# Gated linear attention with a top-2 expert layer on one core: score levels of up to 16 tokens moved from 32x32 tiles in blocks of 32 tokens to 64x64 tiles in blocks of 64

## The chip, the cores and the metric

The kernel runs on one core of a Trainium2 chip. The metric is the device time of one execution in microseconds (us), lower is better; a comparison of two kernels is made of several runs of each on the same chip. The engines that matter here are PE (TensorE: matmuls, and with them the loads of weights), DVE (VectorE), ACT (ScalarE) and POOL (GpSimd). Each runs its own list of instructions in the order in which it is written, and they meet through semaphores: an instruction raises a counter when it is done, another engine waits until the counter has a value.

## The reference, cut to what matters

```python
# x: (8, 1024, 128); 8 heads of 64
xn = layernorm(layernorm(x)) * gamma + beta
q, k, v = heads(xn @ Wq), heads(xn @ Wk), heads(xn @ Wv)
alpha = sigmoid(heads(xn @ Wa + ba))            # a gate for each token and key channel
k = k / max(norm(k), 1e-12)

def step(S, inp):                               # over the 1024 tokens
    q_t, k_t, v_t, a_t = inp
    S = a_t[..., None] * S + k_t[..., None] * v_t[..., None, :]
    return S, einsum('bhji,bhj->bhi', S, q_t)
...
x = x + layernorm(out @ Wo + layernorm(x))
x = x + layernorm(moe(layernorm(x)))            # 8 experts, top 2, and a shared expert
```

## The kernel before, in words

The program has two stages. The attention stage takes 16 groups of 512 tokens (`NG` = 16, half a sequence each); the expert stage (`moe_block`) follows and is not touched.

The recurrence over tokens is computed in chunks of 128 tokens. Inside a chunk the output needs the scores of each query against all earlier keys, with the gates between them multiplied in. The kernel builds these scores in eight **levels** `l` of sizes `SIZE[l]` = 0, 1, 2, 4, 8, 16, 32, 64. Level 0 is the diagonal. At level `l` the tokens are cut in blocks of twice the size `sz`; the second half of a block (queries) meets the first half (keys). Before the next level DVE multiplies queries and keys by gate products, so that they carry the decay to their block's edge. So the levels of one group are a chain: scores, update, scores, update.

A group has 8 heads, as 4 pairs of heads (a pair fills the 128 partitions, 64 for each head). The pairs go through the levels in two halves `c` = 0 and 1, in turn: step 2l is level `l` of half 0, step 2l+1 is level `l` of half 1. One pass over the 16 steps is called a **phase** here. Besides the levels each step holds **items** of other work, by the table `PLAN`: projections (`q`, `k`, `a` for the next group; `n`, `v` for this one), transposes (`t`, `r`, `x`), `kv` products, outputs (`w`, `f`, `o`) and routing logits (`l`). All engines walk the same steps, so the order on each engine is fixed by the table.

What belongs to a level, with the lines of the profile:
- `level` on PE, L436: for levels 0 to 5 the 128 tokens of a chunk are cut in four blocks of 32 (`SMALL`). For each of 2 pairs, 4 chunks, 4 blocks and 2 heads there is one matmul with 32 keys as weights and 32 queries (level 0) or 16 (levels 1 to 5: only the second halves) as columns: 64 matmuls in a half level. The result goes to `L` in PSUM, a 32 x 16 piece next to the other. Level 6 has 32 matmuls with 32 keys and 32 queries, level 7 has 16 with 64 and 64. An f32 matmul is shown in the trace as two MATMUL and two LDWEIGHTS records, so a half level of 64 matmuls is x128 there.
- `merge` on DVE: at level 0 (L694) it multiplies `L` by `SAME` (1 on the diagonal) and writes all of `DIAG`; at levels 1 to 5 (L701) a masked copy puts those entries of `L` that belong to the level into `DIAG`. The matmul gives scores for the whole 32 x 32 block, the mask keeps the pairs of one small block.
- `update` on DVE, L716: the multiplication by gate products, on queries and keys (`KQ`).
- `place_small` on ACT, L484, after level 5: four copies of `DIAG` to the diagonal blocks of `AT`. `place_large` on ACT, L491: the results of levels 6 and 7 from `L` to `AT`.

PE starts level `l` of a half when DVE has merged and updated level `l`-1 of that half. Level 0 waits for the keys (copied by ACT, L463), level 1 also for the gated queries, which POOL makes (`gated_queries`, L560).

Around the turn from one phase to the next stands another chain: DVE normalises the output of the group before (L604, `OSUM`, step 11), POOL adds it to X (L544) and makes the gate products of the next group (`products`, L556), then a power (L519) and the gated queries (L560, two instructions). On DVE `ffn_normed` (L604, `XH`, step 15) stands ahead of the level 0 merges (L694) of the next phase.

Of the kernel before, what the change touches and what calls it, by code (L numbers as in the profile page):

```python
# [6 lines left out]
U32 = mybir.dt.uint32  # L7
ALU = mybir.AluOpType
# [20 lines left out]

SIZE = [0, 1, 2, 4, 8, 16, 32, 64]  # L30
NL = len(SIZE)
SMALL = 32
T_AT = {2: 0, 4: 256, 8: 384, 16: 448, 32: 480, 64: 496, 128: 504}


# [176 lines left out]
def build(nc, x, Wq, Wk, Wv, Wa, ba, Wo, gamma, beta, gate_w, w_gate, w_up, w_down, sw_gate, sw_up, sw_down,  # L212
# [4 lines left out]
    with top:  # L217
        def sbuf(ctx, name, shape, dt=F32):
            return ctx.enter_context(nc.sbuf_tensor(name, shape, dt))
# [34 lines left out]
        with att:  # L254
# [3 lines left out]
            BA = sbuf(att, "BA", [P, NP_])  # L258
            GB = sbuf(att, "GB", [P, 2])
            GW = sbuf(att, "GW", [P, E])  # L260
            MASK = sbuf(att, "MASK", [P, 5, 2 * NT * SMALL // 2], U32)
            SAME = sbuf(att, "SAME", [P, SMALL])
            ST = sbuf(att, "ST", [P, 3, NT, 6])
            MV = sbuf(att, "MV", [P, 3, NT, 2])
            VE = sbuf(att, "VE", [P, 4, NT])
# [12 lines left out]
            KSQ = sbuf(att, "KSQ", [P, 2, GT])  # L278
            N2 = sbuf(att, "N2", [P, NT, H])
            RN = sbuf(att, "RN", [P, NT, H])  # L280
            DIAG = sbuf(att, "DIAG", [P, 2, 4 * NT, SMALL])
            AT = sbuf(att, "AT", [P, 2, 4 * NT, P])
            KTOK = sbuf(att, "KTOK", [P, 2, NT, P])
            S = sbuf(att, "S", [P, NP_, NT + 1, DH])
# [18 lines left out]
            with nc.Block() as block:  # L303
# [22 lines left out]
                def _(pe):  # L326
# [78 lines left out]
                    def level(g, c, l):  # L405
                        if l == 0:
                            pe.wait_ge(s.evac, EVAC["k", g, 2 * c + 1])
                            if g:
                                pe.wait_ge(s.placed, (g - 1) * 6 + 4 + c + 1)
                        elif l <= 6:  # L410
                            pe.wait_ge(s.merged, g * 12 + (l - 1) * 2 + c + 1)
                        else:
                            pe.wait_ge(s.placed, g * 6 + 2 + c + 1)
                        if l == 1:
                            pe.wait_ge(s.qa, g * 2 + c + 1)
                        elif l:
                            pe.wait_ge(s.upd, g * 14 + (l - 2) * 2 + c + 1)
                        sz = SIZE[l]
                        wide = SMALL if l < 6 else sz
                        step, first = (SMALL, 0) if l < 6 else (2 * sz, sz)  # L420
                        many = {0: SMALL}.get(l, SMALL // 2 if l < 6 else sz)
                        for i in range(2):
                            p = 2 * c + i
                            for t in range(NT):
                                for b in range(0, P, step):
                                    for h in range(2):
                                        at = t * P + b
                                        k = KQ[rows(h), g % 2, 1, p, at:at + wide]
# [23 lines left out]
                def _(act):  # L452
# [26 lines left out]
                    def place_small(g, c):  # L479
                        act.wait_ge(s.merged, g * 12 + 10 + c + 1)  # L480
                        if g:
                            act.wait_ge(s.o_done, (g - 1) * NP_ + 2 * c + 2)
                        for b in range(0, P, SMALL):
                            last = nc.scalar.activation(AT[b:b + SMALL, c, :, b:b + SMALL], DIAG[b:b + SMALL, c, :, :], ACT.Copy)  # L484
                        last.then_inc(s.placed, 1)

                    def place_large(g, c, l):
                        sz = SIZE[l]
                        act.wait_ge(s.lev, g * 16 + l * 2 + c + 1)
                        for b in range(0, P, 2 * sz):  # L490
                            last = nc.scalar.activation(AT[b:b + sz, c, :, b + sz:b + 2 * sz].rearrange("p (h n) k -> p h n k", h=2),  # L491
                                                        L[b:b + sz, pairs_of(c), 0:2 * NT * sz].rearrange("p h (n k) -> p h n k", k=sz), ACT.Copy)
                        last.then_inc(s.placed, 1)

                    def take_outputs(g, p):
# [95 lines left out]
                def _(v):  # L591
# [94 lines left out]
                    def merge(g, c, l):  # L686

                        v.wait_ge(s.lev, g * 16 + l * 2 + c + 1)
                        if l == 0:
                            if g:  # L690
                                v.wait_ge(s.placed, (g - 1) * 6 + c + 1)
                            got = L[:, pairs_of(c), 0:2 * NT * SMALL].rearrange("p h (n k) -> p h n k", k=SMALL)
                            same = SAME[:, :].unsqueeze(1).unsqueeze(1).broadcast_to([P, 2, 2 * NT, SMALL])
                            last = nc.vector.tensor_tensor(DIAG[:, c, :, :].rearrange("p (h n) k -> p h n k", h=2), got, same, ALU.mult)  # L694
                        else:
                            sz, n = SIZE[l], 2 * NT * SMALL // 2
# [428 lines left out]
def constants():  # L1125
# [1 line left out]
    import numpy as np  # L1127

    n = np.arange(P)
    r = n % SMALL  # L1130
    second = lambda s: np.array([m * 2 * s + s + i for m in range(SMALL // (2 * s)) for i in range(s)])
    mask = lambda s: (r[:, None] // (2 * s) == second(s)[None, :] // (2 * s)) & (r[:, None] // s % 2 == 0)
    masks = np.stack([np.tile(mask(s), (1, 2 * NT)) for s in SIZE[1:6]], axis=1)
    unit_expert = np.arange(EF).reshape(FT, P) // F
    return {
        "ident": np.eye(P, dtype=np.float32),
        "masks": masks.astype(np.uint32),
        "same": (r[:, None] == np.arange(SMALL)[None, :]).astype(np.float32),
        "sel": (np.arange(2 * E)[:, None, None] % E == unit_expert[None]).astype(np.float32),
        "rank": np.broadcast_to(np.arange(E, 0, -1, dtype=np.float32), (P, E)).copy(),  # L1140
    }
# [18 lines left out]
```

## Time and profile before

| | us |
|---|---|
| median of 3 runs | 1820.63 (1814.95 to 1825.86) |
| the profiled execution | 1818.18 |
| its span in the trace | 1816.4 |
| of it: before the first score level | 33 |
| of it: attention stage, first level to the expert stage | 1151 (33 to 1184) |
| of it: expert stage | 632 |
| PE busy / DVE busy, whole span | 1537.1 / 1208.0 |

The trace gives for each engine the time in which an instruction was in work, and for idle time what ended it. "issue" as the cause of an idle time means that the engine waited for nothing that the profile shows. A matmul's row has its shape as weights x columns; the durations of matmuls overlap, so what a run of matmuls takes is read from the start of its row to the start of the next one. The row "q8 instruction" counts the transfers that bring in the engines' instructions.

### The profile page before, as it was taken

Reading aid. Unit: us, or ns where it says so; the run is one execution under the profiler, and the core shown is the slowest. Engines: PE = TensorE matmul, PEld = TensorE weight load, DVE = VectorE, ACT = ScalarE, POOL = GpSimd, SP = SyncE. Lnnn points to the kernel's source line nnn. Section 1 sums busy time; section 2 is a strip of 40 time slices with the busy share of each in tenths; the row PEclk is TensorE's granted clock in tenths of the full one; section 3 lists DMA queues with packets and bytes.
Section 4 is the critical chain, followed back from the end, with each engine's and each line's share of the span. In section 5 each row is a group of like instructions: output and inputs, shape, how many; then the busy total and the mean of one; then the engine's idle time right before and its main releaser. Section 6 shows DMA issues by size and latency. Waiting matters only on the chain. (4 is left out here: it accounts for less than half of the span.)

```text
span 1816.4 us, 77013 instructions
## 1 busy us (share of the span) xinstructions
PE 1537.1 (85%) x34768; PEld 1166.9 (64%) x34768; DVE 1208.0 (67%) x2710; ACT 694.9 (38%) x1145; POOL 706.5 (39%) x506
## 2 busy tenths in 40 slices
PE   4778878887877887878888777579999999999998
PEld 3566666666766766766666666556666666666665
DVE  1556666566666566556655665477888887888875
ACT  3414424324334234144243342334444444444443
POOL 4413423333243244134332431144455444454444
PEclk9788988889999989988888898689999999999999
DMA  6000000000000000000000000000000000000000
GB/s 172 4 4 4 4 5 4 4 4 4 5 4 4 4 4 3 4 3 4 4 4 4 4 4 4 23 1 7 6 6 12 6 6 6 6 6 12 6 6 12
DMA packets 18947, 17.44 MB, mean 10 GB/s; under 512 B 2672, under 2 KB 16080, under 8 KB 18656
## 3 DMA queue, kind: packets, MB, share of 16 engines
q1 hardware_dynamic: 18656, 12.92, 2.5%
q8 instruction: 261, 4.28, 1.0%
q14 instruction: 30, 0.25, 0.0%
HBM read 8.72 MB, written 4.19 MB: 7 GB/s over the span
## 5 line engine op out<-in xcount | busy, mean ns | idle before, releaser
L1018 POOL TENSOR_TENSOR HGL<-HG,HGH 128x512 fp32r<-128x512 f32 x192 | 248.8, 1299 | 298.6 <-ACT HGH L1003 298.0
L436 PE MATMUL L<-KQ 64*32 64x16 f32 x23552 | 285.2, 195 | 90.9 <-issue 87.6
L436 PEld LDWEIGHTS L<-KQ 64*32 64x32 f32 x23552 | 253.7, 112 | 167.3 <-issue 156.4
L716 DVE TENSOR_TENSOR KQ<-KQ,TT 128x1024 f32<-128x1024 f32 x192 | 266.3, 1387 | 65.6 <-PE L L436 64.3
L519 POOL TENSOR_TENSOR RS<-VE,HALF 128x4 f32<-128x4 f32 (+1 forms) x48 | 60.6, 1262 | 535.9 <-DVE VE L615 324.9
L701 DVE COPY_PREDICATED DIAG<-MASK,L 128x256 f32<-128x256 uint32 x160 | 88.6, 554 | 202.2 <-PE L L436 199.0
L998 ACT ACTIVATE SG<-G 128x512 f32<-128x512 f32 x224 | 134.0, 598 | 191.5 <-PE G L251 190.0
L1044 DVE TENSOR_TENSOR TU<-SG,U 128x512 f32<-128x512 f32 x176 | 120.3, 683 | 86.5 <-PE C L958 81.7
L1003 ACT ACTIVATE HGH<-HG 128x512 fp32r<-128x512 f32 x192 | 120.7, 629 | 86.7 <-DVE HG L1046 84.5
L249 PE MATMUL PJ<-XH,WL 128*128 128x512 f32 x192 | 93.5, 487 | 37.5 <-ACT Q L465 30.6
L1046 DVE TENSOR_TENSOR HG<-TU,C 128x512 f32<-128x512 f32 x176 | 120.9, 687 | 6.1
L519 POOL TENSOR_TENSOR RN<-N,HALF 128x32 f32<-128x32 f32 x16 | 86.8, 5428 | 89.4 <-DVE N L629 89.4
L461 ACT ACTIVATE AL<-PJ,BA 128x512 f32<-128x512 f32 x64 | 44.0, 688 | 200.4 <-PE PJ L251 200.1
L249 PE MATMUL G<-MXH,GUL 128*128 128x512 f32 x224 | 95.3, 425 | 10.3 <-PEq L936 7.7
L497 ACT ACTIVATE OT<-OB 128x512 f32<-128x512 f32 x64 | 38.3, 598 | 166.5 <-PE OB L401 165.9
L469 ACT ACTIVATE KSQ<-PJ 128x512 f32<-128x512 f32 x64 | 38.2, 597 | 161.4 <-PE PJ L251 161.4
L560 POOL TENSOR_TENSOR KQ<-Q,AL 128x1024 f32<-128x1024 f32 x32 | 90.6, 2851 | 0.0
L970 PE MATMUL Y<-HGH,WDL 128*128 128x512 f32 x192 | 90.5, 471 | 0.0
L251 PE MATMUL U<-MXH,GUH 128*128 128x512 f32 x224 | 89.2, 398 | 0.0
L251 PE MATMUL G<-MXH,GUH 128*128 128x512 f32 x224 | 88.9, 397 | 0.0
L250 PE MATMUL G<-MXL,GUH 128*128 128x512 f32 x224 | 88.4, 395 | 0.0
L249 PE MATMUL U<-MXH,GUL 128*128 128x512 f32 x224 | 88.4, 394 | 0.0
(136 smaller groups left out, 3291.2 us busy)
## 6 DMA issues: line engine op xcount, KB each, us to landing
out<-X SPq DMA_DIRECT2D x16, 256.0 KB, 2.3
GUR<-in_L_ffn_w_gate SPq DMA_DIRECT2D x1, 704.0 KB, 17.7
GUR<-in_L_ffn_w_up SPq DMA_DIRECT2D x1, 704.0 KB, 5.6
WD<-in_L_ffn_w_down SPq DMA_DIRECT2D x1, 704.0 KB, 4.8
MASK<-const_masks SPq DMA_DIRECT2D x1, 320.0 KB, 4.1
X<-in_L_attn_x SPq DMA_DIRECT2D x1, 256.0 KB, 2.8
OT<-in_L_attn_Wq SPq DMA_DIRECT2D x1, 256.0 KB, 3.0
OT<-in_L_attn_Wk SPq DMA_DIRECT2D x1, 256.0 KB, 3.8
```

The lines of the kernel that those rows point to most:

```text
L249: nc.tensor.matmul(out, wl, xh, start=True, stop=False)
L251: return nc.tensor.matmul(out, wh, xh, start=False, stop=True)
L436: last = nc.tensor.matmul(L[b:b + wide, 2 * c + h, n * many:(n + 1) * many], k, q, start=True, stop=True)
L519: nc.gpsimd.tensor_tensor(out, base, HALF[:, 0:n], ALU.pow).then_inc(made, 1)
L560: nc.gpsimd.tensor_tensor(KQ[:, g % 2, 0, pairs_of(c), :], Q0[:, pairs_of(c), :], AL[:, pairs_of(c), :], ALU.mult).then_inc(s.qa, 1)
L716: nc.vector.tensor_tensor(kq, kq, gates, ALU.mult).then_inc(s.upd, 1)
L970: nc.tensor.matmul(out, WDL[:, f, :], HGH[:, f % (LAG + 1), :], start=(f == 0), stop=False)
L998: nc.scalar.activation(SG[0:rows, f % 2, :], G[f % 2][0:rows, :], ACT.Silu).then_inc(s.silu_done, 1)
L1003: nc.scalar.activation(HGH[:, (f - 1) % (LAG + 1), :], HG[:, (f - 1) % (LAG + 1), :], ACT.Copy).then_inc(s.hgh_done, 1)
L1018: nc.gpsimd.tensor_tensor(HGL[:, f % (LAG + 1), :], HG[:, f % (LAG + 1), :], HGH[:, f % (LAG + 1), :].bitcast(F32), ALU.subtract).then_inc ...
L1044: nc.vector.tensor_tensor(TU[:, f % 2, :], SG[:, f % 2, :], U[f % 2][:, :], ALU.mult).then_inc(s.tu_done, 1)
L1046: nc.vector.tensor_tensor(HG[:, f % (LAG + 1), :], TU[:, f % 2, :], C[f % 2][:, :], ALU.mult).then_inc(s.hg_done, 1)
```

## The change

Levels 0 to 5 work in blocks of 64 tokens in place of 32. A half level has 2 pairs x 4 chunks x 2 blocks x 2 heads = 32 matmuls, each with 64 keys as weights and 64 queries (level 0) or 32 (levels 1 to 5) as columns. `DIAG` and `L` hold twice as many entries of a token for these levels, 64 a block, of which the masks (now 32 wide, the same for all blocks) keep what they kept before. The merges of DVE handle 1024 (level 0) and 512 (levels 1 to 5) elements a partition in place of 512 and 256. `place_small` is two copies of 64 x 1024 in place of four of 32 x 512. These copies also write the place where level 6 puts its result, so `place_large` of level 6 waits for the `place_small` of its half, which stands two steps ahead on the same engine. `L` keeps a stride of 64 for levels 6 and 7 as well. The mask constant shrinks from 320 KB to 80 KB. Nothing changes in the order of steps and items, on POOL, in `update`, in levels 6 and 7 on PE, or in the expert stage.

```diff
-SMALL = 32
+BLOCK = 64
...
-            MASK = sbuf(att, "MASK", [P, 5, 2 * NT * SMALL // 2], U32)
-            SAME = sbuf(att, "SAME", [P, SMALL])
+            MASK = sbuf(att, "MASK", [P, 5, BLOCK // 2], U32)
+            SAME = sbuf(att, "SAME", [P, BLOCK])
...
-            DIAG = sbuf(att, "DIAG", [P, 2, 4 * NT, SMALL])
+            DIAG = sbuf(att, "DIAG", [P, 2, 4 * NT, BLOCK])
...
-                        wide = SMALL if l < 6 else sz
-                        step, first = (SMALL, 0) if l < 6 else (2 * sz, sz)
-                        many = {0: SMALL}.get(l, SMALL // 2 if l < 6 else sz)
+                        wide = BLOCK if l < 6 else sz
+                        step = BLOCK if l < 6 else 2 * sz
+                        many = BLOCK if l == 0 else BLOCK // 2 if l < 6 else sz
...
-                                            q = KQ[rows(h), g % 2, 0, p, at + first:at + first + wide]
-                                            if l < 6:
-                                                q = q.rearrange("p (m two s) -> p m two s", two=2, s=sz)[:, :, 1, :]
-                                        n = i * NT + t
-                                        last = nc.tensor.matmul(L[b:b + wide, 2 * c + h, n * many:(n + 1) * many], k, q, start=True, stop=True)
+                                            q = KQ[rows(h), g % 2, 0, p, at:at + step].rearrange("p (m two s) -> p m two s", two=2, s=sz)[:, :, 1, :]
+                                        n = (i * NT + t) * BLOCK
+                                        last = nc.tensor.matmul(L[b:b + wide, 2 * c + h, n:n + many], k, q, start=True, stop=True)
...
-                        for b in range(0, P, SMALL):
-                            last = nc.scalar.activation(AT[b:b + SMALL, c, :, b:b + SMALL], DIAG[b:b + SMALL, c, :, :], ACT.Copy)
+                        for b in range(0, P, BLOCK):
+                            last = nc.scalar.activation(AT[b:b + BLOCK, c, :, b:b + BLOCK], DIAG[b:b + BLOCK, c, :, :], ACT.Copy)
...
+                        if l == 6:
+                            act.wait_ge(s.placed, g * 6 + c + 1)
...
-                            out = DIAG[:, c, :, :].rearrange("p n k -> p (n k)").rearrange("p (h m two s) -> p h m two s", h=2, two=2, s=sz)[:, :, :, 1, :]
-                            got = L[:, pairs_of(c), 0:n].rearrange("p h (m s) -> p h m s", s=sz)
-                            mask = MASK[:, l - 1, :].rearrange("p (m s) -> p m s", s=sz).unsqueeze(1).broadcast_to([P, 2, n // sz, sz])
+                            out = DIAG[:, c, :, :].rearrange("p n (m two s) -> p n m two s", two=2, s=sz)[:, :, :, 1, :]
+                            got = L[:, pairs_of(c), :].rearrange("p h (n k) -> p (h n) k", k=BLOCK)[:, :, 0:BLOCK // 2].rearrange("p n (m s) -> p n m s", s=sz)
+                            mask = MASK[:, l - 1, :].rearrange("p (m s) -> p m s", s=sz).unsqueeze(1).broadcast_to([P, 4 * NT, BLOCK // 2 // sz, sz])
                             last = nc.vector.copy_predicated(out, mask, got)
```

On PE, steps 7 to 11 of a phase before (levels 3 to 5, with `v`, `o` and `a` items between them; L249 to L251 are the three matmuls of a projection, L368 the `o` item; a size is the output's, keys x queries for a level):

```order
L436 MATMUL L<-KQ 32x16 x64
L249 MATMUL PJ<-WH,XL 128x512
L250 MATMUL PJ<-WL,XH 128x512
L251 MATMUL PJ<-WH,XH 128x512
L249 MATMUL PJ<-WH,XL 128x512
L250 MATMUL PJ<-WL,XH 128x512
L251 MATMUL PJ<-WH,XH 128x512
L436 MATMUL L<-KQ 32x16 x64
L368 MATMUL PJ<-WO,OT 128x128 x16
```

and the same place in the changed program, where `level` is line L434:

```order
L434 MATMUL L<-KQ 64x32 x32
L249 MATMUL PJ<-WH,XL 128x512
L250 MATMUL PJ<-WL,XH 128x512
L251 MATMUL PJ<-WH,XH 128x512
L249 MATMUL PJ<-WH,XL 128x512
L250 MATMUL PJ<-WL,XH 128x512
L251 MATMUL PJ<-WH,XH 128x512
L434 MATMUL L<-KQ 64x32 x32
L368 MATMUL PJ<-WO,OT 128x128 x16
```

Nothing moved; each run of 64 level matmuls became one of 32.

On DVE, from the last step of a phase to the first level 1 update of the next, before:

```order
L604 TENSOR_SCALAR XH<-X,MV,RS 128x128 x4
L694 TENSOR_TENSOR DIAG<-L,SAME 128x512
L625 TENSOR_REDUCE N<-KSQ 128x8
L694 TENSOR_TENSOR DIAG<-L,SAME 128x512
L625 TENSOR_REDUCE N<-KSQ 128x8
L701 COPY_PREDICATED DIAG<-MASK,L 128x256
L716 TENSOR_TENSOR KQ<-KQ,AL 128x2x512
```

and in the changed program:

```order
L604 TENSOR_SCALAR XH<-X,MV,RS 128x128 x4
L694 TENSOR_TENSOR DIAG<-L,SAME 128x1024
L625 TENSOR_REDUCE N<-KSQ 128x8
L694 TENSOR_TENSOR DIAG<-L,SAME 128x1024
L625 TENSOR_REDUCE N<-KSQ 128x8
L701 COPY_PREDICATED DIAG<-MASK,L 128x512
L716 TENSOR_TENSOR KQ<-KQ,AL 128x2x512
```

Here too the order is the same; the merges are twice as wide.

## Rows read from the trace of the kernel before

**Rows 1.** The page: span, engines, and the queue that brings in instructions
```profile
span 1816.4 us, 77013 instructions
PE 1537.1 (85%) x34768; PEld 1166.9 (64%) x34768; DVE 1208.0 (67%) x2710; ACT 694.9 (38%) x1145; POOL 706.5 (39%) x506
...
q8 instruction: 261, 4.28, 1.0%
```

**Rows 2.** Busy time by stretch; after the stretch its length, then the engines, clock, DMA
```profile
33.00:1184.00 1151.00, 915.06 (x32378) 753.58 (x32378) 696.58 (x1491) 403.95 (x663) 394.79 (x263) 0.88 0.02 5
...
517.10:563.40 46.30, 38.29 (x1415) 32.05 (x1416) 26.94 (x68) 12.01 (x20) 9.76 (x6) 0.93 0.02 4
563.40:587.30 23.90, 18.23 (x614) 13.82 (x615) 18.23 (x28) 13.29 (x22) 15.04 (x11) 0.87 0.01 3
```

**Rows 3.** What PE waited for, 33 to 1184 us: total us, times, longest
```profile
PE L L436 <- issue: 108.1, 97, 2.3
...
PE PJ L250 <- issue: 0.5, 1, 0.5
```

**Rows 4.** PE in order of time, 513 to 523 us: start, us, what, idle before
```profile
513.21 0.49 PE L355 MATMUL PJ<-ident,KQ 128*128 128x128 f32 x3 [0.64 <-issue]
513.62 1.23 PE L436 MATMUL L<-KQ 64*32 64x16 f32 x125
516.78 0.29 PE L436 MATMUL L<-KQ 64*32 64x16 f32 x3 [1.92 <-issue]
...
521.66 1.26 PE L436 MATMUL L<-KQ 64*32 64x16 f32 x128
522.86 1.97 PE L389 MATMUL OB<-AT,V 128*64 128x128 f32 x32
```

**Rows 5.** PE in order of time: level 7, routing logits, level 6
```profile
502.61 1.15 PE L436 MATMUL L<-KQ 64*64 64x64 f32 x32
503.69 0.50 PE L249 MATMUL PJ<-XH,WL 128*128 128x512 f32 x1
...
536.51 0.95 PE L377 MATMUL PJ<-GW,XT 128*128 128x8 f32 x8
...
568.44 0.76 PE L436 MATMUL L<-KQ 64*32 64x32 f32 x64
```

**Rows 6.** What PE waited for, 517.1 to 563.4 us
```profile
PE L L436 <- issue: 4.3, 4, 1.8
```

**Rows 7.** What PE waited for, 303.6 to 353.7 us
```profile
PE L L436 <- issue: 3.2, 3, 1.7
PE OB L389 <- issue: 2.0, 1, 2.0
PE PJ L362 <- issue: 1.8, 1, 1.8
```

**Rows 8.** DVE in order of time, around the turn of a phase
```profile
547.03 0.43 DVE L701 COPY_PREDICATED DIAG<-MASK,L 128x256 f32<-128x256 uint32 x1 [0.45 <-PE L L436]
...
558.00 1.22 DVE L716 TENSOR_TENSOR KQ<-KQ,TT 128x1024 f32<-128x1024 f32 x1
563.40 0.44 DVE L701 COPY_PREDICATED DIAG<-MASK,L 128x256 f32<-128x256 uint32 x1 [4.19 <-PE L L436]
...
576.95 5.22 DVE L604 TENSOR_SCALAR XH<-X,MV,RS 128x128 f32<-128x128 f32 x4
582.10 0.68 DVE L694 TENSOR_TENSOR DIAG<-L,SAME 128x512 f32<-128x512 f32 x1
...
587.30 0.73 DVE L701 COPY_PREDICATED DIAG<-MASK,L 128x256 f32<-128x256 uint32 x1 [2.74 <-PE L L436]
```

**Rows 9.** POOL in order of time, the same turn
```profile
566.07 1.28 POOL L544 TENSOR_TENSOR X<-X,OSUM 128x512 f32<-128x512 f32 x1 [7.46 <-DVE OSUM L604]
...
576.12 5.46 POOL L560 TENSOR_TENSOR KQ<-Q,AL 128x1024 f32<-128x1024 f32 x2
```

**Rows 10.** A DVE group, 33 to 1184 us: busy, mean ns, idle before, what ended it
```profile
L701 DVE COPY_PREDICATED DIAG<-MASK,L 128x256 f32<-128x256 uint32 x160 | 88.6, 554 | 202.2 <-PE L L436 199.0 <-DVE S L651 2.7
```

More of the change, by code:

```diff
@@ L489, in place_large @@
                         act.wait_ge(s.lev, g * 16 + l * 2 + c + 1)
+                        if l == 6:
+                            act.wait_ge(s.placed, g * 6 + c + 1)
                         for b in range(0, P, 2 * sz):
                             last = nc.scalar.activation(AT[b:b + sz, c, :, b + sz:b + 2 * sz].rearrange("p (h n) k -> p h n k", h=2),
-                                                        L[b:b + sz, pairs_of(c), 0:2 * NT * sz].rearrange("p h (n k) -> p h n k", k=sz), ACT.Copy)
+                                                        L[b:b + sz, pairs_of(c), :].rearrange("p h (n k) -> p h n k", k=BLOCK)[:, :, :, 0:sz], ACT.Copy)
                         last.then_inc(s.placed, 1)
@@ L691, in merge @@
                                 v.wait_ge(s.placed, (g - 1) * 6 + c + 1)
-                            got = L[:, pairs_of(c), 0:2 * NT * SMALL].rearrange("p h (n k) -> p h n k", k=SMALL)
-                            same = SAME[:, :].unsqueeze(1).unsqueeze(1).broadcast_to([P, 2, 2 * NT, SMALL])
-                            last = nc.vector.tensor_tensor(DIAG[:, c, :, :].rearrange("p (h n) k -> p h n k", h=2), got, same, ALU.mult)
+                            got = L[:, pairs_of(c), :].rearrange("p h (n k) -> p (h n) k", k=BLOCK)
+                            same = SAME[:, :].unsqueeze(1).broadcast_to([P, 4 * NT, BLOCK])
+                            last = nc.vector.tensor_tensor(DIAG[:, c, :, :], got, same, ALU.mult)
                         else:
-                            sz, n = SIZE[l], 2 * NT * SMALL // 2
+                            sz = SIZE[l]
                             v.wait_ge(s.merged, g * 12 + (l - 1) * 2 + c + 1)
-                            out = DIAG[:, c, :, :].rearrange("p n k -> p (n k)").rearrange("p (h m two s) -> p h m two s", h=2, two=2, s=sz)[:, :, :, 1, :]
-                            got = L[:, pairs_of(c), 0:n].rearrange("p h (m s) -> p h m s", s=sz)
-                            mask = MASK[:, l - 1, :].rearrange("p (m s) -> p m s", s=sz).unsqueeze(1).broadcast_to([P, 2, n // sz, sz])
+                            out = DIAG[:, c, :, :].rearrange("p n (m two s) -> p n m two s", two=2, s=sz)[:, :, :, 1, :]
+                            got = L[:, pairs_of(c), :].rearrange("p h (n k) -> p (h n) k", k=BLOCK)[:, :, 0:BLOCK // 2].rearrange("p n (m s) -> p n m s", s=sz)
+                            mask = MASK[:, l - 1, :].rearrange("p (m s) -> p m s", s=sz).unsqueeze(1).broadcast_to([P, 4 * NT, BLOCK // 2 // sz, sz])
                             last = nc.vector.copy_predicated(out, mask, got)
@@ L1129, in constants @@
     n = np.arange(P)
-    r = n % SMALL
-    second = lambda s: np.array([m * 2 * s + s + i for m in range(SMALL // (2 * s)) for i in range(s)])
+    r = n % BLOCK
+    second = lambda s: np.array([m * 2 * s + s + i for m in range(BLOCK // (2 * s)) for i in range(s)])
     mask = lambda s: (r[:, None] // (2 * s) == second(s)[None, :] // (2 * s)) & (r[:, None] // s % 2 == 0)
-    masks = np.stack([np.tile(mask(s), (1, 2 * NT)) for s in SIZE[1:6]], axis=1)
+    masks = np.stack([mask(s) for s in SIZE[1:6]], axis=1)
     unit_expert = np.arange(EF).reshape(FT, P) // F
@@ L1137, in constants @@
         "masks": masks.astype(np.uint32),
-        "same": (r[:, None] == np.arange(SMALL)[None, :]).astype(np.float32),
+        "same": (r[:, None] == np.arange(BLOCK)[None, :]).astype(np.float32),
         "sel": (np.arange(2 * E)[:, None, None] % E == unit_expert[None]).astype(np.float32),
```

## The prediction

> **What bounds the kernel now.** I read the page first, then the busy time by stretch, then what PE waited for, and last the order of time on PE, DVE and POOL. The reader is to see that the attention stage is 1151 us of the span [rows 2], that PE is busy in 915 us of it, and that by far the largest cause of PE's idle time there is "issue": nine rows, from 108.1 us before L436 down to 0.5 us, 149 us in sum [rows 3]. DVE in its turn waits for PE: 199 us before 160 masked copies, 1.24 us each [rows 10]. So PE sets the pace, and a good part of its pace is not matmul work.
>
> **What "issue" is.** At 516.78 us PE stops for 1.92 us in the middle of a level, where no wait stands in the program: 125 records are done, 3 are left [rows 4]. The stall before it ended at 513.21. Between the two lie 3 + 125 = 128 matmul records, with as many weight loads: 256 instructions in 3.57 us. The page's instruction queue moved 261 packets for 2 x 34768 = 69,536 PE instructions, 266 a packet [rows 1]. The sizes agree, so I read it thus: instructions come to PE in packets of about 256, the next is there 3.6 us after the last at the earliest, and PE stalls when it works through one sooner. A half level is a packet by itself and takes 1.20 us (521.66 to 522.86 [rows 4]).
> The Trainium skill says the opposite of the cost: its page "Runtime: NRT & Kernel Launch", section "Instruction fetch mechanics", has the instructions refilled in blocks of 256, which the rows bear out, but calls the fetch hidden behind the pace of issue. By that rule the 149 us would have another cause and stay; it is a rival below.
>
> **The change part by part.** I split a phase in two: X, from the first merge of level 1 to the last of level 5 (517.10 to 563.40, 46.30 us), and Y, the turn to the next phase (563.40 to 587.30, 23.90 us) [rows 2]. There are 16 of X and 15 of Y.
>
> *Fewer instructions.* Twelve half levels a phase lose 64 records each: 16 x 768 = 12,288 of the stage's 32,378 [rows 2]. At 128 records a packet, 253 packets x 3.6 = 911 us of 1151 before; 157 x 3.6 = 565 us after. In X, 1415 records [rows 2] less 9 x 64 are 839, or 6.6 packets in some 39 us, 5.9 us each. Stalls remain only where two half levels stand close together; I leave 7%. The two X's read have 4.3 us [rows 6] and 3.2 + 2.0 + 1.8 = 7.0 us [rows 7] of issue, mean 5.7. Gain: 16 x 5.7 x 0.93 = 85 us. The other part of the 149 us lies mostly in Y, where something else is next (below).
>
> *Half levels on PE.* No row has 64 keys with 32 queries in four places of the array. Lower bound: level 6, which has as many records (64, two blocks by two heads) with 32 keys, lasts 0.76 us [rows 5], 0.70 by start to start. Upper bound: level 7 takes 1.08 us for 32 records (502.61 to 503.69 [rows 5]), 34 ns each; were blocks not worked side by side, 64 such records would take 2.16 us. I take 1.0. Level 7 keeps two places busy with 16 records each; the new form has four places with 16 each, and level 6 shows that four places run beside one another. That gives 1.08; the columns are half as many, but the weights count too: a logits matmul with 128 weights and only 8 columns still takes 0.95/8 = 0.12 us [rows 5]. Against 1.20 that is 0.2 us for each of the nine half levels in X: 16 x 1.8 = 29 us.
>
> *Wider merges on DVE.* 256 more elements cost 0.27 us where DVE passes one in 1.05 ns ((1.22 - 0.68)/512, L716 against L694 [rows 8]). The copies of levels 1 and 2 take 0.73 for what level 4 does in 0.43 [rows 8], so 2.3 ns an element there: +0.55 each at most. X holds four of these and five of the others: 4 x 0.55 + 5 x 0.27 = 3.6 us more, 30.5 of some 39 us instead of 26.94 of 46.30 [rows 2]. The cover is the 1.24 us by which DVE waits for PE at each copy; a faster PE uses it up. Behind a late merge stands `update`, and behind that PE's next half level. Bounds: 0 and 3.6 us a phase; I take 1 us, 16 us in all, as DVE still has about a fifth of X free.
>
> *The turn Y.* Here a chain of DVE and POOL is nearly as long as PE's work: from the last merge at 563.40 over POOL's addition to X at 566.07 and its products to the gated queries, which end at 576.12 + 5.46 = 581.58; DVE's L604 (`XH`, 5.22 us for four, held back by POOL) and L694 at 582.10 come right behind [rows 8, 9]. It doesn't get shorter: the level 5 merge adds 0.27, both L694 0.54 each. Before the next level 1 merge stand two L694 of 1.2 us and two sums of 512 elements, taken as the 0.68 of L694 with as many: 582.37 + 3.8 = 586.1, against 587.30 now [rows 8]. So of Y's stalls at most 1.2 us comes back here, and in a shorter Y nothing. I take 0.5 us: 15 x 0.5 = 8 us.
>
> *The clock.* The granted clock is 0.88 in the stage [rows 2], so PE stands at 1.2 GHz for about a quarter of it, and a half level would take about twice its 1.0 us there. Less idle time may raise the clock. I take 10 us of gain, bounds -15 and +40.
>
> *Edits with one answer.* `place_small` has half the instructions with the same sum of elements a lane, on ACT, which is busy 404 of 1151 us [rows 2]; the wait of `place_large` is for an instruction two steps earlier on ACT itself. The smaller mask lands before the first level. All three at nothing; if ACT's cover were gone, the copies would still be no longer than before.
>
> **The sum.** 85 + 29 + 8 + 10 - 16 = 116 us off the profiled execution's 1818.2 us (span 1816.4 [rows 1]) gives 1702; the median of the three runs is 2.4 us above the profiled one, so I predict **1705 us**, 6.3% less. The expert stage is unchanged.
>
> **The rivals.**
> - *The bigger tile is slow (slower than before).* If the two blocks of 64 keys don't run beside one another, a half level costs 2.16 us. In X that is 9 x 0.96 = 8.6 us against 5.7 of stalls won back, 3 us a phase, the merges then being covered; in Y PE's 18.23 us become 21.1, still under the chain. 16 x 3 = 48: 1868 us. It decides from 1.20 + 5.7/9 = 1.83 us a half level on. For it: 34 ns a record in level 7. Against: level 6's four places.
> - *DVE takes over.* If all of 3.6 us in X lies on the path, and Y is longer by its 1.35 us instead of shorter: 16 x 2.6 + 15 x 1.85 = 69 us less gain, 1774 us. For it: the levels are one chain through DVE, and DVE would be busy for 78% of X. Against: its waits before the copies.
> - *The stalls are not the fetch* but a cost of PE that stays with the smaller count. Then the 85 us are not won, and 29 + 8 - 16 = 21 us remain, without a better clock: 1800 us. Against: the stall inside a level and the 256 instructions. This is the case that the rule of the Trainium skill's page "Runtime: NRT & Kernel Launch" would lead to.
> - *Better than forecast:* half levels at the lower bound (0.3 us less, 16 x 9 x 0.3 = 43 us) and part of the clock's bound: 1650 us. Against: DVE is then next.
>
> **How the numbers follow.** Forecast, 1665 to 1745: 0.67. DVE takes over: 0.12. Better: 0.09. Stalls stay: 0.05. Slow tile: 0.07. The likeliest gives 1705. The range reaches to 1650 and to 1775, so that it takes in half of the better case and most of DVE's; about 2 in 10 is left out. Faster by over 0.5% (about what a measurement of this kernel can tell from no change) are the forecast, DVE's case, the better one and most of the stalls' case: 0.91. Within 0.5%: 0.02. Slower: 0.07.
>
> **What would show it.** In the profile after: some 160 packets in the instruction queue in place of 261; issue before PE's instructions down from 149 to under 25 us; a half level of levels 1 to 5 at 0.9 to 1.1 us from start to start at the full clock; masked copies of 0.70 us (levels 3 to 5) and up to 1.27 (levels 1, 2), L694 of 1.2; X near 39 us, Y near 23. DVE's waits before the copies should shrink, and PE should now wait for DVE at the turn. The prediction is wrong if issue stays, if half levels pass 1.8 us, or if PE waits for DVE in X by more than some 3 us a phase.

## The result, and the profile after

The changed kernel takes 1685.36 us (median of 4 runs, 1683.95 to 1687.06) against 1821.5 us of the kernel before on the same chip (4 runs): a ratio of 0.9256, 95% interval 0.9226 to 0.9286. On a second chip it was 1682.37 against 1829.89 us, 0.9207 (0.9177 to 0.9237). Medians hold all runs of a kernel, the ratios leave out runs that lie over 1.5% above its fastest. The forecast was 1705 us within 1650 to 1775.

The page of the changed kernel, against [rows 1]:

```profile
span 1684.4 us, 52405 instructions
...
PE 1484.5 (88%) x22480; PEld 1135.0 (67%) x22480; DVE 1273.9 (76%) x2710; ACT 683.1 (41%) x1081; POOL 717.6 (43%) x506
...
q8 instruction: 165, 2.70, 0.7%
```

The span is 132.0 us shorter. PE lost 12,288 matmul records and is *busy* only 53 us less, because most of what went was not busy time. The instruction queue moved 165 packets in place of 261. DVE is busy 66 us more; its wider copies are in that.

What PE waited for in the attention stage (33 to 1052 us), against [rows 3]:

```profile
PE PJ L249 <- ACT Q L463: 32.1, 15, 2.1
PE L L434 <- DVE DIAG L694: 31.1, 14, 2.6
PE PJ L355 <- DVEq L655: 28.1, 16, 3.2
PE PJ L249 <- ACT XH L457: 11.9, 15, 0.8
PE PJ L351 <- DVE XHAT L604: 11.8, 15, 1.7
```

No row with "issue" is left in this view, where nine stood with 149 us. Other waits stand there now, on DVE and ACT; the second row, level 1 waiting for the level 0 merge, is nearly all new (1.1 us before).

The stretches, against [rows 2]: the whole stage, one X with the Y behind it (the same phase as before), and the next X (length, then PE, PEld, DVE, ACT, POOL busy with their instructions, granted clock, DMA):

```profile
33.40:1051.60 1018.20, 861.79 (x20089) 721.09 (x20088) 761.82 (x1490) 391.54 (x599) 406.01 (x263) 0.89 0.01 4
461.83:502.84 41.01, 37.68 (x839) 32.66 (x836) 29.79 (x69) 10.16 (x17) 10.63 (x6) 0.86 0.01 3
502.84:525.96 23.12, 18.31 (x436) 14.23 (x438) 17.88 (x27) 14.51 (x22) 15.49 (x11) 0.89 0.01 2
525.96:565.20 39.24, 35.86 (x827) 30.84 (x824) 29.57 (x66) 9.96 (x17) 10.67 (x6) 0.89 0.01 3
```

The same sums over all 16 X and 15 Y give the account that the rest of this text uses. Each stretch runs from masked copy to masked copy as in the prediction; idle time of PE (gaps above 50 ns, counted in the stretch in which they end) is split into "issue" and other causes, and the remainder is called **filled**: PE at work, at either clock level. The time at the lower level is twice the length times (1 - granted clock), since the clock has two levels, 1.2 and 2.4 GHz.

| us, summed | length | issue | other waits | filled | at the lower level |
|---|---|---|---|---|---|
| X before | 741.6 | 104.3 | 26.7 | 610.6 | 185 |
| X after | 625.0 | 0.0 | 59.0 | 566.0 | 144 |
| Y before | 347.4 | 41.8 | 35.3 | 270.2 | 54 |
| Y after | 337.1 | 0.0 | 69.0 | 268.1 | 61 |

So of 132.6 us that the stage lost, 116.6 went in X and 10.3 in Y; 5.7 lie outside both (the first turn and the last levels). In X 104.3 us of stalls went, 32.3 us of other waits came, and PE's own work took 44.6 us less.

The masked copies and the level 0 merges, against [rows 10]:

```profile
L701 DVE COPY_PREDICATED DIAG<-MASK,L 128x512 f32<-128x512 uint32 x160 | 151.8, 949 | 86.3 <-PE L L434 82.6 <-DVE S L651 3.6
...
L694 DVE TENSOR_TENSOR DIAG<-L,SAME 128x1024 f32<-128x1024 f32 x32 | 38.8, 1212 | 17.2 <-PE L L434 17.2
```

A copy went from 554 to 949 ns, and DVE's wait for PE before the 160 copies from 199.0 to 82.6 us.

Half levels on PE, in order of time. The time of one is from its start to the start of the row behind it:

```profile
482.06 1.14 PE L434 MATMUL L<-KQ 64*64 64x32 f32 x64
483.01 1.39 PE L401 MATMUL OB<-KQ,S 64*64 64x128 f32 x21
...
497.94 1.14 PE L434 MATMUL L<-KQ 64*64 64x32 f32 x64
499.01 0.50 PE L249 MATMUL PJ<-XH,WL 128*128 128x512 f32 x1
...
531.25 1.93 PE L434 MATMUL L<-KQ 64*64 64x32 f32 x64
533.11 2.73 PE L389 MATMUL OB<-AT,V 128*64 128x128 f32 x32
```

0.95 and 1.07 us in the first two, 1.86 in the third, where the granted clock is 0.50. Over the trace 105 half levels without a wait stand at the upper level with a median of 1.065 us, and 17 wholly at the lower with 1.863.

### The profile page after: what moved, and what is told of

Its sections match the earlier page's. It is cut to its first block and busy times, and to the rows that moved or that the text cites. A ratio compares the mean times of both kernels' runs of the same rounds, so it can differ in the third digit from the quotient of the medians.

```text
span 1684.4 us, 52405 instructions
## 1 busy us (share of the span) xinstructions
PE 1484.5 (88%) x22480; PEld 1135.0 (67%) x22480; DVE 1273.9 (76%) x2710; ACT 683.1 (41%) x1081; POOL 717.6 (43%) x506
## 5 line engine op out<-in xcount | busy, mean ns | idle before, releaser
L434 PEld LDWEIGHTS L<-KQ 64*64 64x64 f32 (+1 forms) x13312 | 248.0, 143 | 105.9 <-issue 60.4
L434 PE MATMUL L<-KQ 64*64 64x32 f32 (+1 forms) x13312 | 274.1, 228 | 41.5 <-DVE DIAG L694 31.1
L716 DVE TENSOR_TENSOR KQ<-KQ,TT 128x1024 f32<-128x1024 f32 x192 | 257.2, 1341 | 70.0 <-PE L L434 69.9
L701 DVE COPY_PREDICATED DIAG<-MASK,L 128x512 f32<-128x512 uint32 x160 | 151.8, 949 | 86.3 <-PE L L434 82.6
L249 PE MATMUL PJ<-XH,WL 128*128 128x512 f32 x192 | 90.8, 473 | 37.8 <-ACT Q L463 32.1
L249 PE MATMUL G<-MXH,GUL 128*128 128x512 f32 x224 | 95.3, 425 | 10.4 <-PEq L936 7.8
L251 PE MATMUL U<-MXH,GUH 128*128 128x512 f32 x224 | 89.2, 398 | 0.0
L251 PE MATMUL G<-MXH,GUH 128*128 128x512 f32 x224 | 88.8, 397 | 0.0
L249 PE MATMUL U<-MXH,GUL 128*128 128x512 f32 x224 | 88.3, 394 | 0.0
L250 PE MATMUL U<-MXL,GUH 128*128 128x512 f32 x224 | 88.3, 394 | 0.0
L958 PE MATMUL C<-CT,SEL 16*128 16x512 f32 x176 | 87.3, 496 | 0.0
```

What stands on the lines that cost most here:

```text
L249: nc.tensor.matmul(out, wl, xh, start=True, stop=False)
L250: nc.tensor.matmul(out, wh, xl, start=False, stop=False)
L251: return nc.tensor.matmul(out, wh, xh, start=False, stop=True)
L434: last = nc.tensor.matmul(L[b:b + wide, 2 * c + h, n:n + many], k, q, start=True, stop=True)
L716: nc.vector.tensor_tensor(kq, kq, gates, ALU.mult).then_inc(s.upd, 1)
```

## The experiments

Each kernel was compared with the kernel before on its own chip; where medians are compared across chips the ratio is given too.

### The count alone

The kernel before, with half the records of levels 1 to 5. It keeps the 32-key weights and the narrow copies. Each record has 84 columns in place of 16, so that a half level stays about as long as it was (median 1.29 us against 1.19 at the upper level); half of these levels' scores are left out.

```diff
+                        few = 1 <= l <= 5
+                        if few:
+                            step, many = 64, 84
...
+                                        elif few:
+                                            q = KQ[rows(h), g % 2, 0, p, min(at, GT - many):min(at, GT - many) + many]
...
```

> The kernel before, with half as many matmuls at levels 1 to 5 (two of the four blocks of 32 keys, so half of these scores are left out), each with 84 columns in place of 16, so that a half level still lasts about 1.2 us on PE. DVE's merges are as narrow as before. So the number of PE's instructions alone is changed: 10,240 records fewer, 80 packets of 128. Theory (the stalls come from bringing in instructions): about 181 packets, PE's issue waits from 149 to under 25 us, and without the shorter half levels and without wider merges 1725 us (1705 to 1745). Rival (the gain of the change is array time, the count is hidden): 1815 to 1825 us, issue waits as before.

Measured: 1677.88 us, ratio 0.9182 (0.9143 to 0.9221), so as fast as the changed kernel with half the count, but without its tiles or its wider merges. Issue fell to 23.7 us in the stage, 21.3 of it in Y, where level 0 still has its 128 records a half level.

```profile
q8 instruction: 181, 2.97, 0.7%
```

The time is below the band, and the clock shows a second effect: X stood at a granted clock of 1.00 in 13 of 16 phases (14 us at the lower level in all X, against 185). In X 103 us of issue went and the filled time fell by 53 us, though the half levels are longer; waits rose by 16. Which part of the 53 us comes of the 84 columns, this run alone cannot say; the next one and the run with all 32 queries help to separate the two.

### The count put back

The changed kernel with its wider merges and all else, but 32 keys a record, so that a half level has 128 records again.

```diff
-                                for b in range(0, P, step):
+                                for b in range(0, P, 32 if l < 6 else step):
...
-                                        at = t * P + b
-                                        k = KQ[rows(h), g % 2, 1, p, at:at + wide]
+                                        at = t * P + b // step * step
+                                        own = 32 if l < 6 else wide
+                                        k = KQ[rows(h), g % 2, 1, p, t * P + b:t * P + b + own]
...
```

> The changed kernel with its PE part undone: at levels 0 to 5 each matmul of 64 keys is issued as two of 32 keys with the same columns, 128 records a half level again; merges and copies stay wide. Theory: about 261 packets, issue waits back near 149 us, half levels back at 1.2 us, and the wide merges mostly covered while PE is this slow: 1825 us (1815 to 1845). Rival (the wide merges cost their whole 4.9 us a phase): 1890 us. Second rival (the arrangement of L and DIAG is what helps, not the count): under 1780 us.

Measured: 1824.69 us, ratio 0.9999 (0.9954 to 1.0044): all of the gain is gone. The packet row, and the first row of what PE waited for in the stage:

```profile
q8 instruction: 261, 4.28, 1.0%
```

```profile
PE L L435 <- issue: 101.4, 96, 2.3
```

It says something about the merges too: DVE is busy 56 us more in the sixteen X than before (473.6 against 417.3), and the time is the same. While PE stalls, the wider copies cost nothing that shows (the interval of the ratio is some 8 us either way).

### More columns without fewer records

The kernel before with all 32 queries of a block as columns in levels 1 to 5, in place of 16; count and weights stay.

```diff
-                        many = {0: SMALL}.get(l, SMALL // 2 if l < 6 else sz)
+                        many = SMALL if l < 6 else sz
...
-                                            if l < 6:
-                                                q = q.rearrange("p (m two s) -> p m two s", two=2, s=sz)[:, :, 1, :]
...
-                            got = L[:, pairs_of(c), 0:n].rearrange("p h (m s) -> p h m s", s=sz)
+                            got = L[:, pairs_of(c), 0:2 * n].rearrange("p h (m two s) -> p h m two s", two=2, s=sz)[:, :, :, 1, :]
```

> The kernel before with levels 1 to 5 run against all 32 queries of a block of 32 (32 columns in place of 16), and the merge reading the second halves out of them; the count of records and the tiles stay, the same scores reach DIAG. Fetch theory: the stalls with nothing to wait for stay at about 149 us and the half levels at 1.20 us, so the time stays: 1821 us (1812 to 1830). Clock theory: if columns alone raise the granted clock in X, the time falls though the stalls stay, by up to some 30 us: 1790 us (1780 to 1805).

Measured: 1819.52 us, ratio 0.9946 (0.9909 to 0.9983): about 10 us less than the kernel before on its chip, a small gain that is clear of the interval. The stalls stay:

```profile
PE L L434 <- issue: 108.1, 101, 2.5
```

The time at the lower level in X fell from 185 to 135 us, and it brought 5 of the 742 us in X. Where PE is fed at the pace of its packets, a better clock is worth little: PE only reaches the end of a packet sooner.

### The changed kernel again, and with long half levels

The changed kernel unaltered, on the chip of this and the next run:

> The changed kernel unaltered, on the same chip as the three runs beside it, so that they can be read against it. Expected: its earlier median again, 1685 us within 8 (1677 to 1693).

Measured: 1682.37 us. Its X took 622.3 us (62 of other waits, 560 filled, 131 at the lower level), its Y 333.6.

Then with 84 columns in each record of levels 1 to 5:

```diff
+                                        elif l < 6:
+                                            q = KQ[rows(h), g % 2, 0, p, min(at, GT - 84):min(at, GT - 84) + 84]
...
+                                        if 1 <= l < 6:
+                                            n, many = min(n, GT - 84), 84
```

> The changed kernel with each record of levels 1 to 5 widened from 32 to 84 columns, so that a half level of 64x64 tiles lasts about as long as the 1.20 us that it lasted in the kernel before; the count of records stays. It leaves out the right scores of these levels (the columns overwrite each other). Array theory, the prediction's second term: nine half levels a group of 16 that the path passes, 0.2 us each, 9 x 0.2 x 16 = 29 us: 1714 us (1705 to 1722) with X about 40.9 us. Clock theory: the widened records also keep TensorE at the upper level, as they did in the run that halved the count alone, and this gives back as much or more: 1685 us or below (1660 to 1690), with a granted clock in X above 0.97.

Measured: 1694.85 us, 12.5 more, between the two bands. Both mechanisms are there. A half level at the upper level went from 1.065 to 1.321 us (medians), and the score levels fill 198.6 us of X in place of 161.6: 37 us, as 9 x 16 x 0.256 says. But the time at the lower level fell from 131 to 58 us, and PE's other work in X took 23 us less. X ended 2.2 us longer, Y 11.2.

### Narrow copies, and a narrow level 0 merge

The changed kernel with half of each masked copy left out (256 elements in place of 512):

```diff
-                            out = DIAG[:, c, :, :].rearrange("p n (m two s) -> p n m two s", two=2, s=sz)[:, :, :, 1, :]
+                            out = DIAG[:, c, 0:2 * NT, :].rearrange("p n (m two s) -> p n m two s", two=2, s=sz)[:, :, :, 1, :]
...
```

> The changed kernel with masked copies (L701) of half the width, 256 elements as before; it leaves out half of what levels 1 to 5 merge. Measures what the wider copies cost. Theory (1 us a phase lies on PE's path): 1669 us (1655 to 1682). Rival (DVE has become the bound of X, so that all 3.6 us lie on the path): 1630 us. Other rival (covered): 1685 us.

Measured: 1648.89 us (1643.8 without the slowest of its five runs), ratio 0.8963 (0.8914 to 0.9011): faster than the theory's band, short of the rival's 1630. The same phase as above, X:

```profile
449.02:485.26 36.24, 33.49 (x827) 28.66 (x824) 26.46 (x70) 10.03 (x17) 10.05 (x6) 0.97 0.01 3
```

36.24 us in place of 41.01, with 0.97 for 0.86. In all X, 39.4 us less: only 7.8 of them are waits (59.0 to 51.2); 32.7 are filled time, and the time at the lower level halved, 144 to 77 us. So the width of the copies costs the changed kernel some 37 to 42 us by X and the medians, and 45 to 53 us by the ratios (this chip did not run the changed kernel itself), against 16 in the prediction. Most of it is time that goes with the lower clock; that PE's waits bring that clock about is argued below.

The same for level 0, half of whose merge is left out from the second group on:

```diff
-                            last = nc.vector.tensor_tensor(DIAG[:, c, :, :], got, same, ALU.mult)
+                            n = 2 * NT if g else 4 * NT
...
+                            last = nc.vector.tensor_tensor(DIAG[:, c, 0:n, :], got, same, ALU.mult)
```

> The changed kernel with the level 0 merges (L694) of half the width from the second group on, 512 elements as before; it leaves out half of the diagonal. Theory (the turn Y is bound by the chain of POOL and DVE, in which both L694 stand): about 1 us a turn, 15 us in all, 1670 us (1660 to 1677). Rival (the turn is bound by PE): 1685 us.

Measured: 1644.44 us, ratio 0.9001 (0.8936 to 0.9067), faster than either case has it. Y is 19.1 us shorter, which is 15 times 1.27, near the two half merges (2 x (1.21 - 0.68) = 1.06) and near the forecast. But X, in which no instruction differs, is 24.9 us shorter too, with 88 us at the lower level for 144 (and for 131 in the repeat).

### Sixteen columns

The changed kernel with 16 columns in each record of levels 1 to 5, so with half their scores left out:

```diff
+                                        if 1 <= l < 6:
+                                            q, many = KQ[rows(h), g % 2, 0, p, at + 16:at + 32], 16
```

> The changed kernel with 16 columns in place of 32 in each record of levels 1 to 5; it leaves out half of their scores. It asks what is left in a half level of 64 records, 1.0 us at the upper level. If the columns set it: about 0.7 us, nine half levels a group, 9 x 0.3 x 16 = 43 us less at an unchanged clock, 1640 us (1630 to 1655). If the loads of the 64 weights set it: the half level stays at 1.0 us and the time within 8 us of 1684. If fewer columns lower the granted clock besides: slower than 1690 us with X's clock below 0.88.

Measured: 1700.33 us, ratio 0.9255 (0.9218 to 0.9292), the third of the cases: X's granted clock is 0.85. Half levels at the upper and at the lower level (granted clock 1.00 and 0.50):

```profile
475.29 1.91 PE L436 MATMUL L<-KQ 64*64 64x16 f32 x64
477.12 3.68 PE L389 MATMUL OB<-AT,V 128*64 128x128 f32 x32
...
497.28 1.12 PE L436 MATMUL L<-KQ 64*64 64x16 f32 x64
498.33 0.50 PE L249 MATMUL PJ<-WH,XL 128*128 128x512 f32 x1
```

1.05 and 1.83 us: half the columns, the same half level (medians 1.052 and 1.837). The columns do not set it; it is something that goes with the record, most likely its 64 weights, since level 6 takes 0.69 us from start to start (median of those without a wait in the kernel before) for as many records of 32 keys and 32 columns. And less work did not make the kernel faster: X rose to 638.5 us with 192 us at the lower level. That the whole kernel is slower is not shown beyond the difference of the chips: the median is 15 to 18 us above the changed kernel's, but the ratio is the 0.9256 of the first chip.

### All 64 queries

The opposite edit: all 64 queries of the block, in a row, and the merge reads the second halves.

```diff
-                        many = BLOCK if l == 0 else BLOCK // 2 if l < 6 else sz
+                        many = BLOCK if l < 6 else sz
...
+                                        elif l < 6:
+                                            q = KQ[rows(h), g % 2, 0, p, at:at + step]
...
```

> The changed kernel with levels 1 to 5 run against all 64 queries of the block (64 columns in a row in place of the 32 of the second halves), and the merge reading the second halves out of them; the same scores reach DIAG. Clock theory: the records get longer by less than 0.2 us a half level at the upper level, and the clock of X goes from its mix of 0.88 and 0.97 to above 0.97, which is worth more than that: 1665 us (1650 to 1678). Array theory: columns only cost, so the time goes up by some 10 us: 1695 us (1688 to 1710), with the clock of X as before.

Measured: 1671.5 us, 10.9 less than the changed kernel on the same chip (ratios 0.9132 and 0.9207). A half level takes 1.092 us for 1.065; the time at the lower level in X fell from 131 to 97 us. The direction is that of the clock theory; the clock of X reached 0.92 and not 0.97, and the gain is half of what was expected.

### The turn

At the turn DVE's FFN layer-norm step (L604, `XH`) stands ahead of the level 0 merges. DVE in order of time in the changed kernel, against [rows 8]:

```profile
502.84 0.73 DVE L701 COPY_PREDICATED DIAG<-MASK,L 128x512 f32<-128x512 uint32 x1 [1.11 <-PE L L434]
...
519.44 3.15 DVE L604 TENSOR_SCALAR XH<-X,MV,RS 128x128 f32<-128x128 f32 x4
522.51 1.21 DVE L694 TENSOR_TENSOR DIAG<-L,SAME 128x1024 f32<-128x1024 f32 x1
523.64 0.67 DVE L625 TENSOR_REDUCE N<-KSQ 128x8 f32<-128x512 f32 x1
524.24 1.21 DVE L694 TENSOR_TENSOR DIAG<-L,SAME 128x1024 f32<-128x1024 f32 x1
525.37 0.67 DVE L625 TENSOR_REDUCE N<-KSQ 128x8 f32<-128x512 f32 x1
525.96 1.29 DVE L701 COPY_PREDICATED DIAG<-MASK,L 128x512 f32<-128x512 uint32 x1
```

From 519.44 on DVE waits for nothing; the step is on the path. So it was moved behind the next phase's norm sums:

```diff
+                            if step == 1 and has(-2):
+                                ffn_normed(ph - 2)
...
-                            if step == 15 and has(-1):
-                                ffn_normed(ph - 1)
```

> The changed kernel with VectorE's FFN layer-norm step (the 5.2 us multiplication that stands just before the next phase's level 0 at the turn) put behind the next phase's first norm sums. The prediction took the turn to be bound by VectorE's and GpSimd's own chain, not by TensorE. Chain theory: of the 5.2 us, some 2 us a turn come off the path (GpSimd's own step beside it, 5.46 us long, then ends sooner, but still stands in the way), 15 x 2 = 30 us: 1655 us (1640 to 1668), Y about 20.5 us. Theory that the step is only moved: it delays the merges of the next phase or the feed-forward matmuls by as much as it gave: 1680 us (1672 to 1690).

Measured: 1650.74 us, ratio 0.8982 (0.8932 to 0.9032), as the chain theory had it. The place after the move:

```profile
502.33 1.23 DVE L716 TENSOR_TENSOR KQ<-KQ,TT 128x1024 f32<-128x1024 f32 x1 [1.37 <-PE L L434]
503.47 1.22 DVE L694 TENSOR_TENSOR DIAG<-L,SAME 128x1024 f32<-128x1024 f32 x1
...
507.37 1.61 DVE L604 TENSOR_SCALAR XH<-X,MV,RS 128x128 f32<-128x128 f32 x4
508.90 1.29 DVE L701 COPY_PREDICATED DIAG<-MASK,L 128x512 f32<-128x512 uint32 x1
```

Y sums to 300.8 us in place of 337.1, and level 1's wait for L694 is gone. X stays (626.4), but not because the move cost nothing there: its waits rose from 59.0 to 73.9 us, its filled time fell by about as much. In its old place, beside POOL's gated queries, the step took 3.15 us here and 5.22 in other turns; in the new one it takes 1.61 here and 1.10 to 1.62 in all.

The same edit in the kernel before:

> The kernel before with the same step put off in the same way. If the turn is one chain of VectorE and GpSimd in both kernels, it gives the same 2 us a turn here: 1795 us (1785 to 1808). If the stalls of the instruction fetch swallow what the turn gives (the matmuls of the first levels then wait for their records instead of for VectorE): 1821 us (1812 to 1830).

Measured: 1837.85 us, ratio 0.9998 (0.9970 to 1.0027): nothing. DVE is busy 24 us less in Y there as well (226.4 against 250.0), and Y is 355.3 us, no shorter. The first row of what PE waited for in the stage:

```profile
PE L L436 <- issue: 116.4, 101, 2.6
```

What DVE gave back, PE did not take: its next records were not there yet. The same edit is worth 2 to 3% with 165 packets and nothing with 261. This is the sharpest sign that the packets paced the kernel before.

Both edits that keep the output, together:

> The changed kernel with both edits that keep its output: levels 1 to 5 against all 64 queries of the block, and the FFN layer-norm step put behind the next phase's norm sums. If their gains lie in different stretches (X and Y) they add: 11 us of the one and, by the chain theory, 30 of the other: 1643 us (1628 to 1656). If the second only moves its cost into X: 1670 us (1660 to 1678).

Measured: 1635.09 us, ratio 0.8923 (0.8868 to 0.8978), the fastest version here that computes everything. X is 611.3 us (of the 64 queries) and Y 296.2 (of the move): the gains add.

## Why the prediction was right, step by step

The forecast's mechanism held, and the time came 20 us below it. Three of its terms are off by 10 to 19 us, not all in one direction, so that the sum is nearer than its parts; that is luck. Its terms beside what the two traces show:

| us gained | predicted | measured |
|---|---|---|
| fetch stalls in X | 85 | 104.3 |
| half levels in X | 29 | 24.1 |
| clock, PE's other work in X | 10 | 20.5 |
| other waits in X (predicted as the wider merges) | -16 | -32.3 |
| the turn Y | 8 | 10.3 |
| outside X and Y | 0 | 5.7 |
| sum | 116 | 132.6 |

The row of the half levels is the filled time of the score matmuls in X, 188.1 before and 164.0 after; the clock's row is the rest of the 44.6 us.

- **"What issue is"** was right: 165 packets for some 160, no stall left, no gain without the smaller count, all of the gain with half the count in the old tiles (there with help of the clock). The trace of the kernel before holds a more direct sign: each of the 126 "issue" waits in the stage ended 1.19 to 1.60 us after a packet of the instruction queue had landed (the 71 other waits: 0.2 to 31 us), and from the end of one to the end of the next PE started a multiple of 256 matmuls and weight loads, to within one, in all 125 cases. The rival that the stalls are not the fetch is out. The pace of 3.6 us was read from one pair; over the 54 pairs one packet apart it is 3.29 us at the least and 3.94 in the median. The page "Runtime: NRT & Kernel Launch" of the Trainium skill, section "Instruction fetch mechanics", calls the fetch hidden by the pace of issue. In the kernel before it was not, at 149 us in nine rows.
- **The term of the stalls was mis-sized** by its sample. 5.7 us a phase came from two X [rows 6, 7]; the mean of sixteen is 6.5. The 7% left for half levels that stand close together was not needed.
- **Half levels:** 1.0 us was forecast, 1.065 is the median at the upper level and 1.863 at the lower. At the upper level that is 0.13 us saved, not 0.2; over both levels the mean in X went from 188.1/144 = 1.31 to 164.0/144 = 1.14. "About twice its 1.0 us there" was right; what the forecast did not ask is what the *old* half level takes at the lower level: only 1.38 us (below).
- **The turn** went as worked out: POOL's gated queries, L604, then 1.21 + 0.67 + 1.21 + 0.67 us without a gap. Predicted 22.7 us a turn (563.40 to 586.1), measured 22.5 in the mean.
- **The wider merges** failed as a term. 0.949 us a copy is what was forecast (0.70 and 1.27), but "I take 1 us" a phase was a guess between 0 and 3.6, and the price on the chip is 2.3 us a phase or more (37 to 53 us in 16, above). Waits and lower clock come together there, so that the sum's separate lines for merges and clock were the wrong cut. The row of the other waits is not the merges alone either: with narrow copies 51.2 of its 59.0 us are left. In X the new waits of PE are for the state update (L655, 27.2 us against 12.9) and for `XHAT` (L604, 11.8 us, none before), other work of DVE that a slower PE had covered; the sum has no term for it.
- **The clock** was taken for a small addition of 10 us. The stage's granted clock hardly changed (0.88 to 0.89), yet in the changed kernel it is a large lever: three edits that leave X's matmuls as they are and shorten or move DVE's work, and the repeat without an edit, show PE's filled time in X going with the time at the lower level:

| X of the changed kernel | at the lower level, us | filled, us |
|---|---|---|
| first chip | 144 | 566 |
| repeat | 131 | 560 |
| FFN step moved | 116 | 552 |
| narrow level 0 merge | 88 | 547 |
| narrow copies | 77 | 533 |

That is a third to a half of a microsecond of PE's work for each one at the lower level. Why the level falls is argued from the order of the rows and not shown by an edit that touches the clock alone: PE was idle shortly before. All 31 falls of the clock in the stage of the changed kernel, and all 27 in the repeat, came during an idle time of PE of more than 1 us or at most 1.7 us after one; such places make up a fifth of the stage. But 22 of the 54 idle times of that length were not followed by a fall. This is one that was, at the turn of the changed kernel:

```profile
509.61 0.50 PE L249 MATMUL PJ<-XH,WL 128*128 128x512 f32 x1 [2.15 <-ACT Q L463]
...
511.48 1.98 PE L434 MATMUL L<-KQ 64*64 64x64 f32 x32
513.38 0.79 PE L249 MATMUL PJ<-XH,WL 128*128 128x512 f32 x1
```

The half level of level 7 behind the wait of 2.15 us takes 1.90 us from start to start, at a granted clock of 0.50, where [rows 5] has 1.08.

- **The other rivals:** the slow tile is out with 1.065 us a half level, 1.14 in the mean, against its 1.83. DVE did not take over: it is busy 29.79 of 41.01 us in X and still waits 82.6 us for PE before its copies. But it came near: PE waits for DVE in X for 45.7 us, 2.9 a phase (3.1 in the repeat), where the prediction had named some 3 us as a sign against itself. The better case had half levels at 0.7 us, which no run showed; what the forecast fell short of is stalls and clock.

## What to carry to other kernels

Where a program is one long list of small matmuls, compare the idle time that ends in "issue" with the count of instructions and of packets before looking at shapes or waits: while packets paced the engine here, a shorter wait elsewhere bought nothing (ratio 0.9998), a better clock half a percent (0.9946), and wider copies cost nothing that showed (0.9999). Once the count is halved, all of these get a price at once, and terms that look separate in a sum (a wait, the clock, a longer copy) move together. Take the mean of a stall over all phases from the trace, not from the two that were looked at.

## What the runs showed of the hardware that was not expected

- A half level of 128 records with 32 keys takes 1.19 us at the upper level and only 1.38 at the lower (9 of them in the kernel before, one shown here: 592.02 to 593.40), while 64 records with 64 keys go from 1.065 to 1.863. So with 32 keys and 16 columns a half level hardly follows the clock, and with 64 keys it does. It is not the small weights alone: with 32 keys and 84 columns (64 records, the count alone) a half level goes from 1.294 to 2.396 us (three of them at the lower level). What sets the pace of the short records is not shown.

```profile
592.02 1.45 PE L436 MATMUL L<-KQ 64*32 64x16 f32 x128
593.40 0.91 PE L389 MATMUL OB<-AT,V 128*64 128x128 f32 x6
```

- With 64 keys the columns are nearly free up to 64: 1.052, 1.065 and 1.092 us a half level with 16, 32 and 64 columns, then 1.321 with 84.
- More columns can be faster: 64 in place of 32 gave 1671.5 us (0.9132, against 0.9207 for the changed kernel on that chip). 16 in place of 32 gave 1700 us on another chip (ratio 0.9255), which is no faster; that it is slower is not shown.
- The clock fell in the stage of the changed kernel only with idle time of PE: 31 of 31 falls, as told above.
